# Attention sums transposed in 32x32 blocks by VectorE and projected by four products a tile, with the routing steps in another order

**Trace summary.** The page is one execution under the profiler, slowest core; times in us unless marked ns, Lnnn a source line. Parts: engine busy times, 40 slices in busy tenths (PEclk is TensorE's granted clock), DMA queues, the critical chain, the costliest instruction groups (busy, mean ns, idle before and its releaser), DMA issues.

```text
span 485.0 us, 7542 instructions
## 1 busy us (share of the span) xinstructions
PE 450.7 (93%) x2707; PEld 213.2 (44%) x2707; DVE 210.5 (43%) x768; ACT 315.6 (65%) x413; POOL 186.8 (39%) x211
## 2 busy tenths in 40 slices
PE   5979999999999999999999988689999999999983
PEld 3532232333233333332333323356777777676531
DVE  6570220222863128641576656403343343433346
ACT  2537899999999999999999984313332323322314
POOL 4897000000101741017422736411666656566500
PEclk9995899999999999999999998899999999999997
DMA  3158879980000110001000117034564656610183
GB/s 103 66 122 134 171 132 214 349 331 1 1 1 8 49 35 2 0 2 56 30 2 10 38 46 240 6 101 112 167 182 135 187 164 187 180 36 21 33 325 86
DMA packets 46566, 49.31 MB, mean 102 GB/s; under 512 B 6549, under 2 KB 35229, under 8 KB 46528
## 3 DMA queue, kind: packets, MB, share of 16 engines
q1 hardware_dynamic: 41920, 42.71, 32.1%
q0 software_dynamic: 4608, 6.11, 3.9%
HBM read 28.99 MB, written 23.22 MB: 108 GB/s over the span
## 4 chain that ended last, share of the span: by engine, by line
PE 75%; DVE 9%; ACT 8%; issue 3%; DMA 2%; SPq 1%; POOL 1%; ACTq 0%; POOLq 0%; DVEq 0%
PE banks L782 22%; PE banks L946 15%; PE banks L768 15%; PE banks L965 9%; ACT probs L599 6%; PE banks L899 2%; PE banks L933 2%; PE banks L795 2%; DVE attT L1178 1%; PE banks L812 1%; PE banks L711 1%; POOL slots_dram L506 1%; PE banks L834 1%; PE banks L697 1%; DMA ksplit<-kparts 1%
## 5 line engine op out<-in xcount | busy, mean ns | idle before, releaser
L599 ACT ACTIVATE probs<-banks 128x1024 f32<-128x1024 f32 x256 | 238.6, 1069 | 11.7 <-PE banks L768 11.3
L782 PE MATMUL banks<-probs,vals 128*32 128x512 f32 x1024 | 140.1, 620 | 1.6 <-DVE attT L1178 0.6
L768 PE MATMUL banks<-qst,kst 34*128 34x512 f32 x512 | 104.1, 470 | 3.6 <-ACT probs L599 2.1
L515 POOL DMA_INDIRECT routed_dram<-region x80 | 78.2, 978 | 61.3 <-DVE region L1416 39.6
L506 POOL DMA_INDIRECT slots_dram<-rows,slot_u x64 | 63.2, 988 | 90.2 <-DVE slot_u L1310 48.6
L768 PEld LDWEIGHTS banks<-qst,kst 34*128 34x128 f32 x512 | 43.2, 188 | 104.5 <-ACT probs L599 95.4
L651 ACT ACTIVATE xnT<-banks 128x320 f32<-128x320 f32 x64 | 28.0, 437 | 81.1 <-PE banks L946 80.0
L946 PE MATMUL banks<-region 128*128 128x320 f32 x256 | 75.4, 437 | 1.8 <-ACT region L643 0.9
L946 PEld LDWEIGHTS banks<-region 128*128 128x128 f32 x256 | 45.8, 190 | 24.7 <-issue 9.2
L1405 DVE TENSOR_TENSOR region<-xnT,banks 128x320 f32<-128x320 f32 x64 | 31.2, 488 | 53.4 <-ACT xnT L651 53.4
L498 POOL COPY rows<-xf 128x512 f32<-128x512 f32 x14 | 8.5, 648 | 109.4 <-DVE xf L1228 108.0
(11 more groups left out here) (185 smaller groups left out, 383.7 us busy)
## 6 DMA issues: line engine op xcount, KB each, us to landing
slots_dram<-blank SPq DMA_DIRECT2D x16, 325.0 KB, 11.9
region<-slots_dram SPq DMA_DIRECT2D x32, 130.0 KB, 2.3
routed_dram<-zeros SPq DMA_DIRECT2D x16, 256.0 KB, 9.3
region<-L_ffn_wg_dram SPq DMA_DIRECT2D x16, 256.0 KB, 3.3
region<-L_ffn_wu_dram SPq DMA_DIRECT2D x16, 256.0 KB, 3.6
region<-L_ffn_wd_dram SPq DMA_DIRECT2D x16, 256.0 KB, 2.6
region<-qsplit SPq DMA_DIRECT2D x12, 256.0 KB, 7.8
qsplit<-qparts SPq DMA_DIRECT2D x4, 512.0 KB, 8.6
```

Of the source, the lines that this page charges most:

```text
L515: gp.indirect_dma_start(out=routed_dram[:, :], out_offset=bass.IndirectOffsetOnAxis(ap=yrow[:, k % XR, c:c + 1].bitcast(U32), axis=0), in_ ...
L599: sc.activation(probs[:, p % PBUFS, :], banks[:, s:s + 2, :].rearrange("p a n -> p (a n)"), ACT.Exp, scale=SCALE).then_inc(exp_done, 1)
L768: last = te.matmul(banks[:, 2 * (p % SBUFS) + side, :].rearrange("p (h n) -> p h n", h=REP), kst[rows_of, keys:keys + P], qst[rows_of, t % ...
L782: mm = te.matmul(banks[32 * g:32 * g + VW, PV_BANK, :], vals[:, g, (t // KT) * KT + kt, :], probs[:, (p - 1 + g % HALF) % PBUFS, g // HALF ...
```

**Timings so far.**

- time, median of 3 runs: 485.28 us (484.48 to 485.62)
- the profiled execution's own time, its span: 486.77 us, 485.0 us
- TensorE matmul busy: 450.7 us (93%)
- ScalarE busy: 315.6 us (65%)
- VectorE busy: 210.5 us (43%)
- GpSimd busy: 186.8 us (39%)
- 100 to 200 us: TensorE, ScalarE, VectorE busy: 99.12, 96.45, 46.66 us
- granted TensorE clock there: 1.00 of full speed
- chain that ended last, TensorE's share: 75%

**Reference program.**

```python
q = (x @ Wq).reshape(B, T, 16, 8)            # 16 heads of 8, 4 groups of keys and values
scores = jnp.einsum('bqhd,bkhd->bhqk', q, k) * SCALE
weights = jax.nn.softmax(scores, axis=-1)
out = jnp.einsum('bhqk,bkhd->bqhd', weights, v)
out = out.reshape(B, T, 128) @ Wo
x = x + _layernorm(out)
# then on _layernorm(x): scores against 8 group and 32 expert centroids,
# the top 4 of 8 groups, the top 4 experts in them, softmax of the 4 scores,
# a position for each choice in its expert's buffer (capacity 320),
# 32 experts (silu(x wg) * (x wu)) wd, a shared expert, and the sum
```

**Change tried.** The sums are no longer copied, transposed by TensorE and transposed back. VectorE transposes the bank in blocks of 32x32, which puts each query's 8 values and their denominator beside each other on the query's partition (four groups of 32 partitions, one for each group of heads), divides in SBUF, and transposes the blocks back into the layout of the sums. `wo_s` now holds `Wo` in four parts, spread to the same 32-row groups with zeros between, and four accumulated products project a tile. The steps of the tiles move: ScalarE copies only tile 14's sums, and the routing of part 3 (tiles 12 and 13) stands wholly ahead of the end of tile 15.

```diff
@@ -28,7 +28,7 @@
 PARTS = [(0, 4), (4, 4), (8, 4), (12, 2), (14, 2)]
 LAST = len(PARTS) - 1
 EARLY = 2
-COPIED_FROM = 11
+COPIED = 14
 SUM_BANKS = [0, 1, 6, 7]
 SBUFS, PBUFS = 3, 6
 QBUFS = 3
@@ -97,7 +97,7 @@
         dest_id = sb("dest_id", [P, TILES * TOPK], I32)
         xs = sb("xs", [P, TILES, D])
         wqkv = sb("wqkv", [P, P + 2 * GROUPS * HD])
-        wo_s = sb("wo_s", [P, D])
+        wo_s = sb("wo_s", [P, REP, D])
         cent = sb("cent", [NC, D])
         cent_sq = sb("cent_sq", [NC, D])
         centT = sb("centT", [D, NC])
...
@@ -389,6 +387,9 @@
                 for side in range(2):
                     sp.dma_start(qlanded[side * SIDE + SHIFT0:side * SIDE + STACK, :],
                                  shift_dram[:, side * HEADS // 2 * TOK:(side + 1) * HEADS // 2 * TOK]).then_inc(shift_stacked, 16)
+            sp.wait_ge(wo_blank, 1)
+            for g in range(GROUPS):
+                sp.dma_start(wo_s[g * VW:g * VW + HD], Wo[g * REP * HD:(g + 1) * REP * HD, :].rearrange("(h d) n -> d h n", d=HD)).then_inc(wo_loaded, 16)
             sp.wait_ge(zeros_ready, 1)
             sp.wait_ge(blank_ready, 2)
             for e in range(EPAIRS):
@@ -457,6 +458,7 @@
             gp.affine_select(out=head_of[:], in_=head_of[:], compare_op=ALU.is_ge, fill=0.0, base=HD - 1,
                              pattern=[[HD, HEADS]], channel_multiplier=-1).then_inc(consts_ready, 1)
             gp.memset(zeros[:], 0.0).then_inc(zeros_ready, 1)
+            gp.memset(wo_s[:], 0.0).then_inc(wo_blank, 1)
             gp.memset(vals[:], 0.0).then_inc(vals_zero, 1)
             pool.wait_ge(vals_zero, 1)
             gp.memset(vals[:, :, :, HD:HD + 1], 1.0).then_inc(vals_zero, 1)
@@ -589,20 +591,19 @@
             def copy_sums(t):
 
                 act.wait_ge(pv_ready, t + 1)
-                act.wait_ge(attT_psum, t + 1 - CT)
+                act.wait_ge(projected, t + 1 - CT)
                 sc.copy(attT[:, t % CT, :], banks[:, PV_BANK, :]).then_inc(pv_copied, 1)
 
-            gates_at = {7 * SEG + 2: 0, 11 * SEG + 2: 1, 14 * SEG + 1: 2, PAIRS - 1: 3}
+            gates_at = {5 * SEG + 12: 0, 9 * SEG + 12: 1, 13 * SEG + 12: 2, 15 * SEG + 11: 3}
             for p in range(PAIRS):
                 act.wait_ge(scores_ready, p + 1)
                 s = 2 * (p % SBUFS)
                 sc.activation(probs[:, p % PBUFS, :], banks[:, s:s + 2, :].rearrange("p a n -> p (a n)"),
                               ACT.Exp, scale=SCALE).then_inc(exp_done, 1)
-                if p % SEG == 1 and p // SEG > COPIED_FROM:
-                    copy_sums(p // SEG - 1)
+                if p == (COPIED + 1) * SEG + 1:
+                    copy_sums(COPIED)
                 if p in gates_at:
                     gate(gates_at[p])
-            copy_sums(TILES - 1)
 
 
             def routing_root(k, n):
...
@@ -786,33 +787,19 @@
                     mm.then_inc(pv_ready, 1)
 
 
-            def turn(t, free, bank=ROUTE_BANK):
+            def project(t):
                 def step():
-                    pe.wait_ge(*sums_out(t))
-                    if free:
-                        pe.wait_ge(*free)
+                    k = max(k for k, (t0, n) in enumerate(PARTS) if t0 <= t)
+                    pe.wait_ge(att_ready, t + 1)
+                    if t == 0:
+                        pe.wait_ge(centT_ready, 1)
+                    if t == PARTS[k][0] and 0 < k < LAST:
+                        pe.wait_ge(pos_taken, k)
+                    at = (t - PARTS[k][0]) * P
                     for hh in range(REP):
-                        last = te.transpose(banks[:, bank, hh * P:(hh + 1) * P], attT[:, t % CT, hh * P:(hh + 1) * P], ident[:])
-                    last.then_inc(attT_psum, 1)
-                return step
-
-            def turn_back(k):
-                def step():
-                    t0, n = PARTS[k]
-                    pe.wait_ge(att_ready, t0 + n)
-                    for t in range(n):
-                        last = te.transpose(banks[:, bank_of(k), t * P:(t + 1) * P], att[:, (t0 + t) % CT, :], ident[:])
-                    last.then_inc(attnT_psum, 1)
-                return step
-
-            def project(k, tiles=None):
-                def step():
-                    pe.wait_ge(attnT_ready, k + 1)
-                    for t in tiles or range(PARTS[k][1]):
-                        last = te.matmul(banks[:, bank_of(k), t * P:(t + 1) * P], attnT[:, t * P:(t + 1) * P], wo_s[:],
-                                         start=True, stop=True)
-                    if t == PARTS[k][1] - 1:
-                        last.then_inc(proj_psum, 1)
+                        last = te.matmul(banks[:, bank_of(k), at:at + P], attT[:, t % CT, hh * P:(hh + 1) * P], wo_s[:, hh, :],
+                                         start=(hh == 0), stop=(hh == REP - 1))
+                    last.then_inc(projected, 1)
                 return step
 
             def turn_normed(k, free):
@@ -855,29 +842,23 @@
 
             def centroids():
                 pe.wait_ge(centn_ready, 1)
+                pe.wait_ge(wo_loaded, 16 * GROUPS)
                 te.transpose(banks[:, ROUTE_BANK, 0:NC], cent[:], ident[0:NC, 0:NC]).then_inc(centT_psum, 1)
 
             def ready_to_go_on():
                 pe.wait_ge(centT_ready, 1)
-                pe.wait_ge(cent_loaded, 64)
+                pe.wait_ge(cent_loaded, 48)
                 pe.wait_ge(consts_ready, 12)
 
             steps = {
-                (1, 6): centroids, (1, 11): turn(0, (centT_ready, 1)),
-                (2, 3): turn(1, (att_ready, 1)),
-                (3, 3): turn(2, (att_ready, 2)), (3, 12): ready_to_go_on,
-                (4, 3): turn(3, (att_ready, 3)), (4, 6): turn_back(0), (4, 9): project(0, range(0, 2)), (4, 12): project(0, range(2, 4)),
-                (5, 10): turn(4, (proj_taken, 1)),
-                (6, 1): turn_normed(0, (att_ready, 5)), (6, 4): score(0), (6, 9): turn(5, (scores_taken, 1)),
-                (7, 3): positions(0, (att_ready, 6)), (7, 7): turn(6, (pos_taken, 1)),
-                (8, 3): turn(7, (att_ready, 7)), (8, 6): turn_back(1), (8, 9): project(1, range(0, 2)), (8, 12): project(1, range(2, 4)),
-                (9, 10): turn(8, (proj_taken, 2)),
-                (10, 1): turn_normed(1, (att_ready, 9)), (10, 4): score(1), (10, 9): turn(9, (scores_taken, 2)),
-                (11, 3): positions(1, (att_ready, 10)), (11, 7): turn(10, (pos_taken, 2)),
-                (12, 3): turn(11, (att_ready, 11)), (12, 5): turn_back(2), (12, 7): project(2, range(0, 2)), (12, 9): project(2, range(2, 4)),
-                (13, 3): turn(12, (proj_taken, 3)), (13, 6): turn_normed(2, (att_ready, 13)), (13, 9): score(2),
-                (14, 1): positions(2, None), (14, 4): turn(13, (pos_taken, 3)), (14, 7): turn_back(3), (14, 10): project(3),
-                (15, 3): turn(14, (proj_taken, 4)), (15, 6): turn_normed(3, (att_ready, 15)), (15, 9): score(3),
+                (1, 8): centroids, (1, 13): project(0), (2, 7): project(1), (3, 7): project(2), (3, 12): ready_to_go_on,
+                (4, 5): project(3), (5, 1): turn_normed(0, None), (5, 4): score(0), (5, 13): positions(0, None),
+                (6, 5): project(4), (6, 9): project(5), (7, 6): project(6),
+                (8, 5): project(7), (9, 1): turn_normed(1, None), (9, 4): score(1), (9, 13): positions(1, None),
+                (10, 5): project(8), (10, 9): project(9), (11, 6): project(10),
+                (12, 5): project(11), (13, 1): turn_normed(2, None), (13, 4): score(2), (13, 13): positions(2, None),
+                (14, 4): project(12), (14, 7): project(13),
+                (15, 2): turn_normed(3, None), (15, 4): score(3), (15, 12): positions(3, None),
             }
             for p in range(SBUFS):
                 score_pair(p)
@@ -909,10 +890,8 @@
                                          start=(h == 0), stop=(h == HC - 1))
                 last.then_inc(shout_psum, 1)
 
-            positions(3, None)()
-            turn(15, None, TAIL_BANK)()
-            turn_back(LAST)()
-            project(LAST)()
+            project(14)()
+            project(15)()
             pe.wait_ge(shared_loaded, 48)
             shared_up(0)
             turn_normed(LAST, (proj_taken, LAST + 1))()
...
@@ -1175,9 +1154,19 @@
             def take(t):
 
                 dve.wait_ge(pv_ready, t + 1)
-                ve.tensor_copy(attT[:, t % CT, :], banks[:, PV_BANK, :]).then_inc(pv_taken, 1)
-                if t + AHEAD < TILES:
-                    round_q(t + AHEAD)
+                ve.transpose(turned[:], banks[:, PV_BANK, :]).then_inc(pv_taken, 1)
+                dve.wait_ge(pv_taken, t + 1 if t < COPIED else t)
+
+            def take_copied(t):
+
+                dve.wait_ge(pv_copied, 1)
+                along(ve.transpose(turned[:], attT[:, t % CT, :]))
+
+            def along(ins):
+
+                steps[0] += 1
+                ins.then_inc(att_chain, 1)
+                dve.wait_ge(att_chain, steps[0])
 
```

(93 more changed lines are left out.)

**Outcome.** New time over old: 1.0623, so slower.

The changed kernel takes 516.12 us (median of four runs, 514.11 to 536.25) beside 485.21 us for the kernel before on the same chip. The ratio is 1.0623, with a 95% interval of 1.0589 to 1.0657: the change makes it 6.2% slower, about 31 us. The highest of the four runs is a disturbed one that the ratio leaves out. The profiled executions have spans of 513.3 and 485.0 us, 28.3 us apart, and what follows accounts for that difference.

What follows compares the result with a forecast made beforehand. ScalarE was taken to bound attention. Copies -1.8, TensorE's work -2, end of attention -2.2 and late takes +1 sum to -5.0 us, giving 480.3 us, range 477.5 to 484.3.

Steps and rivals of the forecast that it cites:

- ScalarE sets the pace, and TensorE's work counts only where it makes ScalarE wait.: In attention's 256 exponentials, ScalarE was taken as the bound: 192 of them keep it busy 179.5 us, idle ahead 6.9 us.
- VectorE has room; I add 1 us for late takes.: Per tile, a block transpose replaces VectorE's copy and a second is added; place(k) ends about when next sums come due: +1 us.
- A block transpose is as long as the copy.: On VectorE, the sums copy of 0.691 us becomes a block transpose assumed to be of the same length.
- The way to the slower side that was named with 488 us: PSUM block transpose at twice copy time, late sums every tile, about 0.5 us waits, no end gain; slower overall 0.13.
- TensorE: 1.0 us a tile before, 0.72 after, so 2 us for ScalarE.: TensorE's tile transposes and projections: 4.5 us saved over 16 tiles, of which ScalarE was estimated to regain 2 us.
- Three copies of 0.603 us leave ScalarE, 1.8 us.: Between exponentials, three of ScalarE's sums copies were to go, saving 1.8 us.
- The end of attention shrinks from 4.72 to about 2.5 us.: From last weighting to last projection: with part 3's routing done ahead, a gain of 2.2 us.

**Why the prediction was wrong.**

The forecast was 480.3 us, 5 us faster; measured were 516.12 beside 485.21 us. The main cause is the load of `Wo`: it was moved from the head of the load queue to behind the reads of the queries, and the centroid step was made to wait for it. TensorE stood 17.24 us at that step and ScalarE's idle time in the first 100 us grew by 19.1 us. The second cause is that VectorE takes the sums of tiles 4, 8 and 12 late, behind its normalizations, which grew ScalarE's idle time by 9.4 us. The new projections grew it by a further 2.6 us. All three are read from the two traces; none was taken away in a run of its own.

- **"ScalarE sets the pace, and TensorE's work counts only where it makes ScalarE wait."** This held, and it is why the loss can be read from one figure: exponentials as long as before, idle time ahead of them 42.7 us instead of 11.7.
- **The sum had no term for the load of `Wo`.** This is the step that failed most, and it is an omission: the prediction priced arithmetic and copies and passed over two lines of the diff, a load at another place and a new wait for it. The trace of before already held the numbers. The last four reads of the queries are issued from 70.96 to 72.68 us there, so a load behind them could not be issued before about 73 us; TensorE reaches tile 1, pair 8 at about 64.6 us, two pairs behind its centroid step at 62.66. With the 7.8 us that such reads took to land there (256 KB, median), the wait comes out at about 16 us, an estimate; it was 17.24. The load did take that long: the last piece of 16 KB landed 7.56 us after its issue, with four reads of 256 KB, 7.5 us each, issued from 67.59 us on ahead of it, and writes of 325 KB from 71.81 us on behind it. The Trainium skill, "DMA: Bandwidth & Descriptors", section "Queues, rings and completion order", states that each DMA engine consumes the descriptors of a ring in order; the 16 KB pieces landing no faster than the 256 KB reads ahead of them agrees with that, though no run here tells it from plain sharing of bandwidth.
- **"VectorE has room; I add 1 us for late takes."** The mechanism was named and its size was wrong by a factor of nine, 9.4 us for 1. VectorE has room on average (46.0 of 100 us busy from 100 to 200 us). But it was put in the wrong place: the prediction looked at the end of routing, where the take is 0.7 us late and costs ScalarE nothing, and not at the two normalizations, 10.8 us in one piece that starts 8.5 us before the sums are complete. The clock added to it: after one such wait of 2.11 us, 5.9 us ran at a granted clock of 0.50.
- **"A block transpose is as long as the copy."** Right: 0.712 us from PSUM and 0.712 us from SBUF, beside 0.691 for the copy. The Trainium skill, "VectorE: DVE Perf Modes", section "The three transpose paths", has the block transpose of VectorE as one of 32x32 blocks, each turned by itself, and not a full transpose; the new kernel is built on just that, and this length is what it costs here for 128x512 floats. The way to the slower side that was named with 488 us had a transpose of twice the copy's time in it, and that did not happen; its other two parts did, in another shape: VectorE was late for the sums, at three tiles with about 3 us each and not at every tile with 0.5, and the end gained nothing.
- **"TensorE: 1.0 us a tile before, 0.72 after, so 2 us for ScalarE."** Wrong: nothing was saved, and ScalarE waits 2.6 us longer behind these steps. The 28 projection records counted as 28 products were 28 passes, two a product, for 14 tiles. A tile took 0.66 us forward, 0.16 back and 0.36 for the projection, 1.18 us, and takes 1.16 us now, in eight passes.
- **"Three copies of 0.603 us leave ScalarE, 1.8 us."** Right: only the copy of tile 14 is left between exponentials.
- **"The end of attention shrinks from 4.72 to about 2.5 us."** Wrong: from the last weighting at 316.44 to the end of the last projection at 321.30 it is 4.86 us. The chain is the one that was priced, but VectorE comes to it 0.92 us late, because the routing of part 3 and tile 14 (a transpose, a division, a transpose, from 315.27 to 317.33) are still before it; and the last projection takes 1.81 us instead of 0.71, with twice the passes (eight, for one tile; before it was four, for two tiles) and at a granted clock of 0.61 from 319.4 to 321.3 us; at full clock eight passes take 1.16. This is the end, first VectorE, then TensorE, of the changed kernel:

```profile
316.62 0.71 DVE L1189 STREAM_TRANSPOSE attT<-turned 128x512 f32<-128x512 f32 x1
317.36 0.72 DVE L1157 STREAM_TRANSPOSE turned<-banks 128x512 f32<-128x512 f32 x1
...
318.73 0.71 DVE L1189 STREAM_TRANSPOSE attT<-turned 128x512 f32<-128x512 f32 x1
...
319.49 1.81 PE L800 MATMUL banks<-wo_s,attT 128*128 128x128 f32 x8 [0.95 <-DVE attT L1189]
```

Put into the sum of -5.0 us, the measured amounts give: 19.1 for the load, 8.4 more for late takes, 4.6 more for TensorE's work (2.6 lost where 2.0 were to be gained) and 2.6 more for the end (0.35 lost where 2.2 were to be gained). That is +29.7 us. The exponentials add 0.4 us, and the start of attention, 1.75 us sooner with no part of the change in it, takes 1.75 us off. That leaves the 28.3 us between the two traces.

The two main losses taken away would not make the change a gain: 513.3 - 19.1 - 9.4 = 484.8 us, beside 485.0, and 1.75 us of that are the luck of the start. This is an estimate from the two traces, which supposes that the losses do not overlap with anything else.

**What to carry to other kernels.**

Read every line of a diff that moves a load or adds a wait, before pricing any arithmetic: for each, the time at which the queue gets to it, how long loads issued then take to land, and the time at which the waiting engine arrives. Here those three numbers were 70.4 to 71.4, 7.6 and 61.9 us. And an engine that is busy for less than half of the time can still be late: what counts is the longest piece of work that it does before it comes back to a shared buffer, and when that piece starts against the moment the buffer becomes full.

**What the traces showed of the hardware.**

- A wait of TensorE of 2.11 us came three times in the same place of the program. Behind the one at tile 4 the products ran at their usual 1.07 us and a granted clock of 1.00; behind the one at tile 8 the granted clock was 0.50 for 5.9 us; behind the one at tile 12 it was 0.72 over the 6 us from 268 us on. ScalarE lost 1.8, 4.4 and 3.2 us more at these places than in the kernel before, so the length of the gap alone does not tell its price.
- VectorE's block transpose of 128x512 floats takes the same time from PSUM and from SBUF, 0.712 us.
- A product of floats with 128 rows and 128 columns is recorded as two passes on TensorE here (128 records for 64 products, 1.16 us for eight), and a transpose of the same size as one, of about 0.16 us (64 records for 64 transposes, 0.66 us for four).
